# Products without a reader in TensorE's waits, in a kernel of attention and routed experts

## What was changed

A helper `fill(n, bank)` issues n products of a 128 x 128 and a 128 x 256 block of the tokens `xt` (32-bit floats) into a PSUM bank; nothing reads their results. It is called at three kinds of places: in the first lines of `attention` (three products in a segment of one block, five otherwise), ahead of the first scores of each following segment (two), and, in the first segment alone, behind the wait for the keys' low parts (30), ahead of the queries (4) and ahead of the first scores (10).

```diff
             routing["tensor"](pe)
 
+            def fill(n, bank=6):
+
+                for _ in range(n):
+                    pe.matmul(ps[:, bank, 0:QB], xt[:, 0, 0:P], xt[:, 1, 0:QB], start=True, stop=True)
+
             def turn_x(j, s):
...
                 first, second = turns_of(0, s, 0)
                 first()
+                fill(2)
                 if c == 1:
                     for t in range(w):
                         mine.pop(0)()
+                    fill(1)
                     second()
                 else:
                     pe.wait_ge(max_ready, (s * H + HG - 1) * QT + 1)
                     turn_x(1, s)
+                    fill(1)
                     second()
+                    fill(2)
                     queries(1, s)
...
                 if c == 0:
                     pe.wait_ge(klo_ready, KU)
+                    fill(30, 3)
                     turn_x(0, s)
                     pe.wait_ge(wq_in, 32)
+                    fill(4, 3)
                     queries(0, s)
...
                     def waits_first():
                         pe.wait_ge(qlo_ready, CC * (s + 1))
+                        fill(2 if c > 0 else 10, 3)
                         pe.wait_ge(ks_in, (seg + 1) * STACK_K)
                         pe.wait_ge(qs_in[0], (s + 1) * STACK // G)
                         first()
```

## The computation

```python
def _expert(x, Wqkv, bqkv, Wo, bo, g1, be1, W1, bf1, W2, bf2, g2, be2):
    b, s, d = x.shape
    qkv = x @ Wqkv.T + bqkv
    q, k, v = jnp.split(qkv, 3, axis=-1)
...
    attn = jax.nn.softmax(jnp.einsum('bhqd,bhkd->bhqk', q * scale, k), axis=-1)
    ctx = jnp.einsum('bhqk,bhkd->bhqd', attn, v).transpose(0, 2, 1, 3).reshape(b, s, d)
    ctx = ctx @ Wo.T + bo
    x = _layernorm(x + ctx, g1, be1)
    h = jax.nn.gelu(x @ W1.T + bf1, approximate=False)
    h = jax.nn.gelu(h @ W2.T + bf2, approximate=False)
    return _layernorm(x + h, g2, be2)
...
_, idx = jax.lax.top_k(probs, K)
...
return jnp.einsum('ebsd,bse->bsd', eo, gated)
```

## Where the time went without the edit

| | us |
|---|---|
| median of three runs (2426.0 to 2451.96) | 2449.2 |
| the profiled execution | 2448.96 |
| its span in the profile | 2447.3 |
| TensorE products busy | 2048.1 (84%) |
| VectorE busy | 1142.0 (47%) |
| ScalarE busy | 760.6 (31%) |
| GpSimd busy | 601.2 (25%) |

### Profiler output for the unedited kernel

One profiled execution on the slowest core, in us unless ns is written; L12 is line 12 of the kernel. 1 busy time (PEld: TensorE's weight loads), 2 busy tenths in 40 slices (PEclk: granted clock), 3 DMA queues, 4 the chain that ended last, 5 costly groups with the idle time before them and its releaser, 6 DMA issues. The chain is left out here.

```text
span 2447.3 us, 35269 instructions
## 1 busy us (share of the span) xinstructions
PE 2048.1 (84%) x11966; PEld 1330.2 (54%) x11967; DVE 1142.0 (47%) x2058; ACT 760.6 (31%) x1432; POOL 601.2 (25%) x606
## 2 busy tenths in 40 slices
PE   7997576399899989999899998889899999862968
PEld 4543335256555756665566665655657556541743
DVE  4433776434365354553636334354555344415453
ACT  1212210033254244333434332243343343220202
POOL 0000220522133143313324231132333223125000
PEclk9998797677998999898999978889998988865979
DMA  8000001512420313233231223423112514303000
GB/s 326 1 0 6 24 0 31 179 35 51 91 71 7 85 29 71 65 81 69 83 75 33 66 70 81 90 65 80 29 27 64 126 25 111 81 8 95 1 10 35
DMA packets 94311, 151.72 MB, mean 62 GB/s; under 512 B 19664, under 2 KB 48240, under 8 KB 91952
## 3 DMA queue, kind: packets, MB, share of 16 engines
q1 hardware_dynamic: 89088, 133.72, 21.0%
q0 software_dynamic: 4912, 14.42, 1.8%
HBM read 50.57 MB, written 29.10 MB: 33 GB/s over the span
## 5 line engine op out<-in xcount | busy, mean ns | idle before, releaser
L1370 DVE TENSOR_REDUCE moe_mx<-moe_banks 128x1 f32<-128x1024 f32 x340 | 406.3, 1219 | 290.6 <-PE moe_banks L1619 279.9
L1525 ACT ACTIVATE moe_prob<-moe_banks 128x512 f32<-128x512 f32 (+1 forms) x736 | 374.5, 531 | 369.2 <-PE moe_banks L1642 353.2
L1642 PE MATMUL moe_banks<-moe_qs,moe_ks 98*128 98x256 f32 (+1 forms) x1472 | 348.0, 343 | 52.2 <-ACT moe_prob L1525 39.6
L1642 PEld LDWEIGHTS moe_banks<-moe_qs,moe_ks 98*128 98x128 f32 x1472 | 271.1, 226 | 194.0 <-ACT moe_prob L1525 106.1
L1276 POOL TENSOR_TENSOR moe_acc<-moe_prob 128x512 f32<-128x512 f32 (+1 forms) x184 | 202.8, 1123 | 547.8 <-ACT moe_prob L1525 547.3
L1619 PE MATMUL moe_banks<-moe_ks,moe_qs 96*128 96x512 f32 x680 | 289.3, 512 | 52.8 <-DMA moe_qs<-moe_qlo 31.1
L1652 PE MATMUL moe_banks<-moe_prob,moe_val 128*32 128x256 f32 (+1 forms) x2944 | 242.5, 408 | 1.1
L1619 PEld LDWEIGHTS moe_banks<-moe_ks,moe_qs 96*128 96x128 f32 x680 | 127.8, 218 | 145.5 <-issue 56.7
L1588 PE MATMUL moe_banks<-moe_w,moe_ht 128*128 128x256 f32 x624 | 163.5, 393 | 0.0
L1603 PE MATMUL moe_banks<-moe_x1t,moe_w 128*128 128x256 f32 (+1 forms) x736 | 147.7, 356 | 13.8 <-ACT moe_x1t L1489 13.6
L1399 DVE SCALAR_TENSOR_TENSOR moe_klo<-moe_banks,moe_bk,moe_khi 128x512 fp32r<-128x512 f32 x64 | 47.8, 750 | 236.4 <-ACT moe_khi L1531 236.0
(11 more groups left out here) (370 smaller groups left out, 2530.5 us busy)
## 6 DMA issues: line engine op xcount, KB each, us to landing
moe_ks<-moe_khi SPq DMA_DIRECT2D x256, 128.0 KB
slots<-early_zeros SPq DMA_DIRECT2D x16, 1024.0 KB, 25.1
moe_ks<-moe_klo SPq DMA_DIRECT2D x128, 128.0 KB
moe_w<-in_moe_w SPq DMA_DIRECT2D x16, 1024.0 KB, 6.2
moe_qs<-moe_qhi SPq DMA_DIRECT2D x184, 64.0 KB
moe_xq<-slots SPq DMA_DIRECT2D x23, 256.0 KB, 2.8
moe_qs<-moe_qlo SPq DMA_DIRECT2D x92, 64.0 KB
slots<-moe_x POOLq DMA_DIRECT2D x23, 256.0 KB, 3.0
```

The source lines that it names most:

```text
L1370: v.tensor_reduce(mx[:, h % 2, t:t + 1], ps[:, 2 * t:2 * t + 2, :].rearrange("p a n -> p (a n)"), AX, ALU.max)\
L1525: a.activation(prob[:, i % 2, x, :, 0:w * P], ps[:, 4 + x % 2, :].rearrange("p (c n) -> p c n", n=QB)[:, :, 0:w * P], ACT.Exp, scale=SCALE ...
L1642: mm = pe.matmul(ps[:, 4 + x % 2, c * QB:c * QB + w * P], ks[:, HG * g + x, (2 * i + c) * P:(2 * i + c + 1) * P], qs[:, j % 2, HG * g + x, ...
```

## Forecast, written ahead of the run

TensorE, nearly always busy in the expert stage, was taken as the bound, so clock losses count in full. 42 us from averted falls, against about 8 us of added cost, gave 34 us less: 2415 us, between 2378 and 2449.

## Measured

Faster: a run takes 1.1% less time than it did.

The changed kernel took 2411.06 us (median of four runs, 2400.81 to 2416.81) against 2440.21 us for four runs of the kernel before: a ratio of 0.9892, with a 95% interval of 0.9846 to 0.9938. When it was timed again later, ten runs gave 2421.36 us and a ratio of 0.9945 (0.9910 to 0.9979). So it is faster by about half a per cent to one per cent. Single runs of either kernel spread over 30 to 40 us.

What follows compares the result with a forecast made beforehand.

Steps and rivals of the forecast that it cites:

- The bound and the price of a fall: Expert stage, TensorE nearly always busy: one-block attention's first half takes 30.2 us, about 23 at full clock; about 7 us lost.
- twice as long from 579 us on: Start of a one-block attention: after gaps of 1.01 and 0.39 us the clock falls and instructions take twice as long.
- Six of nine falls averted: Low clock at nine one-block segment starts; filling products avert six falls at 7 us each, 42 us less.
- The cost of the products: 136 added products, some 64 us, mostly in waits; pairs and two-block segments' delays cost about 8 us together.
- the pair ahead of the first scores: Two products ahead of following segments' first scores: cost 0.9 us where the queries have already arrived.
- The first segment about even: First segment: the 30 products take 14 us of a 17.5 us wait, and the segment comes out about even.
- The way to the slower side: Gaps left, some 0.4 to 0.9 us, still drop the clock; half the products' 64 us on the path gives 2480 us.

## Review

### Why the prediction was right, and where its steps missed

The forecast was 2415 us, between 2378 and 2449, by way of TensorE's clock; measured were 2411.06 us, and 2421.36 us when the kernel was timed again. The way was the right one; that the total came so near is in part luck. The forecast took 34 us off a time of 2449.2 us for the kernel before, whose 24 later runs had a median of 2436.09. Against the runs taken beside it, the change gained 29.2 us at first (2440.21 to 2411.06) and 12.9 us when timed again (2434.22 to 2421.36), less than half of the 34.

The main cause of the gain is the three added products at the start of the attention in segments of one block. They fill gaps behind which TensorE's granted clock used to fall from its full level, 2.4 GHz, to half of it. In the profiled executions the attention of the six segments of full width took 281.3 us in all before and 242.9 us after, 38.4 us less, where the span lost 32.1. With these three alone the kernel took 2413.3 us (ratio 0.9882); with all the others but these, 2440.89 us (1.0031); with all of them at their places but almost without work, 2449.87 us (1.0044). In four profiled executions with the three at full size 16 of 24 such attentions were spared (took less than 41 us), in four without them 3 of 24.

**The bound and the price of a fall: right, the price a little small.** The forecast held that the first half of such an attention would take about 23 us at the full clock in place of 30.2, a price of about 7 us. It took 21.5 us where the clock held: 8.7 us. Each of the four attentions that were spared took 6.8 to 8.7 us less than the same one before. That instructions take twice as long from 579 us on was read too strongly: the row named has 0.99 us for 0.74, and the turning behind it 1.06 for 0.60.

**Six of nine falls averted: too many, at too small a price.** The forecast had 42 us from six averted falls of 7 us. In the profiled execution three of the six full-width attentions ran at 1.00 throughout and a fourth at 0.96, all between 38.1 and 38.5 us; one fell later and took 42.5, one fell nearly as before (47.3). That makes 38.4 us, near the 42 by luck: fewer falls were averted, but for more each. Of the four segments of half width, the three that can be cut in the same way gained nothing: 117.9 us before, 119.1 after, at clocks of 0.61 to 0.67. Two of the three still have a wait for ScalarE of 3.2 and 2.5 us behind the second turning, which no product fills; the third began at the low clock behind a wait of 3.6 us, was at the full clock from the third added product on, and fell again some 6 us into the loop. And a two-block attention lost its clock where it had not before and took 84.6 us in place of 77.6; executed again, the same kernel took 77.5 us there. The forecast priced all nine starts alike and had no term for a fall in a longer segment.

**The cost of the products: about the size forecast, but not cleanly shown.** The forecast counted 136 products and 64 us of work, of which 8 us would be on the path. There are 134, as ten segments have one block and not nine. Where the queries had already arrived, the pair ahead of the first scores cost what was said: two preparations grew from 52.26 to 53.12 and from 52.23 to 53.12 us, 0.9 us each. The fifteen preparations behind the first grew by 7.1 us (687.1 to 694.2), and the attentions of two and three blocks by 0.6 us (552.2 to 552.8), that one loss of 7 us included. But both sums move by as much without an added product: with the three products in one-block segments alone they were 679.6 and 566.1 us.

**The first segment about even: slightly better.** The forecast had the 30 products take 14 us of a wait of 17.5 us. The preparation of that segment was 2.9 us shorter, and 2.3 us shorter with its 44 products alone, which left the kernel as a whole where it was (ratio 1.0015). The 30 products fill 13.1 us of that wait for DMA, but 5.15 us of idle time remain behind them, and the next instructions run at half the clock as before (1.12 us for a turning that takes 0.60 at the full clock).

**The way to the slower side did not come about:** the forecast named, as the strongest case against itself, that the gaps that are left still let the clock fall, so that the products only delay (2480 us). The clock does still fall in part: with the three products 8 of 24 attentions were not spared.

**What stays open** is what a single start depends on, and why the attentions of two and three blocks sum to anything from 548.7 to 566.1 us in these executions. Whether the other 104 products cost anything is open too: the three alone gave 0.9882 (0.9832 to 0.9932), all of them 0.9892 (0.9846 to 0.9938) in four runs and 0.9945 (0.9910 to 0.9979) in ten, and the intervals overlap.

### What to carry to other kernels

Where TensorE is the bound, look for stretches at half the granted clock and go back to the gaps ahead of them: a few full-size products there, no longer than the wait, can pay far more than they cost, here three products of 0.4 us for 7 to 9 us in each attention that was spared. Put them only where the trace shows a fall behind a short gap: the 104 put elsewhere brought nothing that these runs show. Judge such a change from many runs and by how many stretches are spared, for a single profile holds a good part of chance.

### What the runs showed of the hardware

Short gaps are enough for a fall (1.01 and 0.39 us at one start of the kernel before), and the same gaps do not always lead to one. With the three products of one-block segments alone, two segments of one execution began with the same instructions, at distances equal within 0.03 us. The timeline of TensorE, behind a wait of 1.15 us in either:

```profile
576.00 0.50 PE L1647 MATMUL moe_banks<-moe_qs,moe_ks 98*128 98x256 f32 x2 [1.15 <-ACT moe_prob L1525]
...
577.89 0.80 PE L1647 MATMUL moe_banks<-moe_qs,moe_ks 98*128 98x256 f32 x2 [0.20 <-ACT moe_prob L1525]
...
1079.63 0.50 PE L1647 MATMUL moe_banks<-moe_qs,moe_ks 98*128 98x256 f32 x2 [1.15 <-ACT moe_prob L1525]
...
1081.53 0.50 PE L1647 MATMUL moe_banks<-moe_qs,moe_ks 98*128 98x256 f32 x2 [0.21 <-ACT moe_prob L1525]
```

In the first the same product takes 0.80 us from 577.89 on, and that attention took 47.41 us; in the second it stays at 0.50, and the attention took 39.69. Nothing ahead of 577.89 in these rows tells the two apart, so the instant at which the clock is set may lie differently against the program; that is an inference, not a measurement. The Trainium skill (TensorE: Matmul & The Clock Gate, Part 1: The HAM clock gate) says that the window in which the clock's monitor counts activity runs freely and does not restart with the kernel, and that the point at which the clock changes varies between runs of one kernel. The traces agree with the second point: executed twice, the changed kernel spared the attention at 1067.69 only the second time (47.31 and 39.69 us) and the one at 1937.40 only the first (38.29 and 49.24 us). The times of whole runs go with the clock too: of 24 runs of the kernel before, the shortest, 2411.17 us, had a mean granted clock of 0.882, and the longest, 2451.51 us, one of 0.861.

A second thing: small products do not stand in for large ones. With 32 columns of weights and 16 moving columns in place of 128 and 256, the pair took 0.3 us, left 0.71 us of the gap idle, and five of six attentions were not spared.
